# The loads of the routed rows issued by ACT, two blocks ahead, in the experts of a vision layer with attention and mixture of experts

## The diff under test

SP keeps the weight loads and no longer issues row loads. ACT issues the row loads of block s in the round in which it copies out the turned rows of block s-2. It reads their offsets from a row `off_row` that DVE fills with one more copy once the table is there. ACT's three steps of the experts move from lags 0, 1, 2 to 2, 3, 4. SP's first three blocks of weights no longer have a wait for the dispatch among them.

```diff
-            def load_rows(s, v, u, tiles):
-                wait(sp, S["x_turned_e"], s - RING + 1)
-                wait(sp, S["act_ready"], s - RING + 1)
-                settled(sp, S["sp_settled"])
-                for i in range(2):
-                    sp.dma_start(xe[:, u, i, :], sent[bass.ds(tiles[i][0], P), :]).then_inc(rows_in[u], 16)
...
-            load_weights(0, 0, 0, first[0])
-            sp.wait_ge(S["pads_out"], 16 * (EXPERTS + 1))
-            for u in range(2):
-                sp.wait_ge(rows_sent[u], 16 * TOPK * (TILES // 2))
-            load_rows(0, 0, 0, first[0])
-            for s in range(1, AHEAD):
+            for s in range(AHEAD):
                 load_weights(s, 0, s, first[s])
-                load_rows(s, 0, s, first[s])
...
-                tiles = entries(nc, ENG.SP, table_rows(s))
-                load_rows(s, v, u, tiles)
-                load_weights(s, v, u, tiles)
+                load_weights(s, v, u, entries(nc, ENG.SP, table_rows(s)))
...
-            walk(act, BLOCKS, [(xeT_out, 0), (silu, 1), (aeT_out, 2)], RING)
+            def load_rows(s, v, u):
+                if isinstance(s, int) and s == 0:
+                    act.wait_ge(S["slots_set"], 1)
+                    act.wait_ge(S["pads_out"], 16 * (EXPERTS + 1))
+                    for k in range(2):
+                        act.wait_ge(rows_sent[k], 16 * TOPK * (TILES // 2))
+                row = off_row[0:1, 4 * s:4 * s + 4] if isinstance(s, int) else off_row[0:1, bass.ds(4 * s, 4)]
+                _, offs = nc.values_load_multi_w_load_instructions(
+                    row, engines=(ENG.Activation,), min_val=0, max_val=SPARE, skip_runtime_bounds_check_because=CLAMPED)
+                wait(act, S["x_turned_e"], s - RING + 1)
+                wait(act, S["act_ready"], s - RING + 1)
+                settled(act, S["act_settled"])
+                for i in range(2):
+                    act.dma_start(xe[:, u, i, :], sent[bass.ds(offs[i], P), :]).then_inc(rows_in[u], 16)
+
+            walk(act, BLOCKS, [(xeT_out, 2), (load_rows, 0), (silu, 3), (aeT_out, 4)], RING)
...
+                offs = table[:, :].rearrange("a (n c) -> a n c", c=T_COLS)[:, :, T_OFF]
+                then(dve.tensor_copy(off_row[:, :].rearrange("a (s n) -> a s n", n=4)[:, :, 0:2], offs[:, 0:2 * BLOCKS].rearrange("a (s n) -> a s n", n=2)))
```

More of the change, by code:

```diff
@@ L199, in program @@
         minus_half = sb("minus_half", [P, 1])
-        names = ("steps_settled pool_settled pe_settled sp_settled consts_in weights_in tok_w_in small_in late_in "
+        names = ("steps_settled act_settled pool_settled pe_settled sp_settled consts_in weights_in tok_w_in small_in late_in "
                  "half_set wtg_ready wtg_mean wtg_centred bias_mm tok_bias_ready xi_exp xi_rec bias_set "
@@ L286, in program @@
         table = sb("table", [1, 2 * P * T_COLS], I32)
+        off_row = sb("off_row", [1, BLOCKS * 4], I32)
         slot_row = sb("slot_row", [1, (BLOCKS + DOWN) * 4], I32)
@@ L467, in _ @@
             pool.memset(slot_row[:, :], 0)
+            pool.memset(off_row[:, :], 0)
             pool.memset(counts[:, 0, :], 0.0).then_inc(S["counts_start"], 1)
```

## The program it belongs to

```python
comb = jnp.zeros((T, E), x.dtype).at[jnp.arange(T)[:, None], topk_i].add(topk_w)
h = jax.nn.silu(jnp.einsum('th,eih->eti', x, eg_w)) * jnp.einsum('th,eih->eti', x, eu_w)   # H=256, INTER=128
routed = jnp.einsum('eti,ehi,te->th', h, ed_w, comb)
return (shared + routed).reshape(B, S, H)
```

## The kernel as it stood

| | |
|---|---|
| time, median of 3 (lowest to highest) | 767.42 us (765.82 to 767.51) |
| the profiled execution: its time, its span | 765.4 us, 763.5 us |
| mean granted clock of TensorE | 0.948 of full speed |
| PE, DVE, ACT, POOL busy | 635.7, 448.4, 301.1, 421.1 us |
| queue q1 (SP's loads), q0 (indirect DMAs), q10 | 88.96, 36.83, 7.08 MB |

### Profiler output for the unedited kernel

How to read it: one execution, slowest core, us unless ns; L and a number is a source line. 1 busy time by engine, 2 the same in 40 slices (tenths; PEclk the granted TensorE clock), 3 DMA queues, 4 the chain that set the end, 5 groups by cost and what they waited for, 6 DMA issues and landing times.

```text
span 763.5 us, 18231 instructions
## 1 busy us (share of the span) xinstructions
PE 635.7 (83%) x4372; PEld 525.8 (69%) x4373; DVE 448.4 (59%) x1611; ACT 301.1 (39%) x634; POOL 421.1 (55%) x495
## 2 busy tenths in 40 slices
PE   4788879999987787776735999999999999996585
PEld 3576656787765676665624878888888888885453
DVE  2655537888874887788761444544544545454474
ACT  0012145565553756666512333333333333331022
POOL 2455536667670477777770555655555555566231
PEclk9899999999997989999877999999999999999698
DMA  9667516655553234432224576676776655553894
GB/s 315 199 206 227 179 63 181 173 147 138 142 143 108 84 126 133 130 124 104 98 105 124 178 233 211 201 234 205 217 222 194 200 175 162 160 166 104 290 390 194
DMA packets 85816, 133.36 MB, mean 175 GB/s; under 512 B 13584, under 2 KB 65040, under 8 KB 85776
## 3 DMA queue, kind: packets, MB, share of 16 engines
q1 hardware_dynamic: 64560, 88.96, 39.6%
q0 software_dynamic: 13440, 36.83, 13.1%
q10 hardware_dynamic: 7776, 7.08, 2.7%
HBM read 134.21 MB, written 54.83 MB: 248 GB/s over the span
## 4 chain that ended last, share of the span: by engine, by line
SPq 27%; issue 26%; PE 18%; POOL 12%; DVE 6%; DMA 4%; ACT 4%; ACTq 1%; POOLq 0%; DVEq 0%
SPq L428 8%; SPq L420 7%; SPq L103 6%; PE bank L1094 3%; PE bank L1228 3%; POOL dispatched_rows L524 3%; POOL shared L504 3%; POOL rs L475 3%; PE bank L1287 3%; DMA xe<-dispatched_rows 2%; ACT dsp L646 2%; SPq L375 2%; PE bank L1132 1%; POOL sc L512 1%; PE bank L1110 1%
## 5 line engine op out<-in xcount | busy, mean ns | idle before, releaser
L534 POOL DMA_INDIRECT expert_rows<-shared,ids x172 | 164.9, 959 | 138.6 <-DVE shared L1053 107.7
L1287 PE MATMUL bank<-shared,pr 128*128 x688 | 164.1, 382 | 0.0
L1287 PEld LDWEIGHTS bank<-shared,pr 128*128 128x128 f32 x688 | 125.1, 192 | 13.8
L1043 DVE TENSOR_SCALAR kept_ids<-xe,lowest,cst 128x1 uint32<-128x1 uint32 x172 | 39.2, 269 | 156.4 <-ACT pr L661 147.3
L524 POOL DMA_INDIRECT dispatched_rows<-dsp,desti x108 | 106.1, 982 | 32.5 <-issue 32.5
L475 POOL TENSOR_TENSOR rs<-ve,minus_half 128x1 f32<-128x1 f32 x72 | 43.8, 610 | 117.2 <-DVE ve L728 115.5
L655 ACT ACTIVATE pr<-bank 128x512 f32<-128x512 f32 x86 | 51.4, 597 | 98.8 <-PE bank L1265 98.7
L1303 PE MATMUL bank<-shared,pr 128*128 x344 | 88.4, 380 | 0.0
L661 ACT ACTIVATE pr<-bank 128x256 f32<-128x256 f32 x86 | 33.0, 384 | 99.7 <-PE bank L1287 99.7
L1265 PE MATMUL bank<-cst,xe 128*128 128x128 f32 x344 | 53.4, 278 | 15.6 <-DMA xe<-dispatched_rows 15.6
L1265 PEld LDWEIGHTS bank<-cst,xe 128*128 128x128 f32 x344 | 42.3, 143 | 28.7 <-issue 11.9
(11 more groups left out here) (168 smaller groups left out, 1194.8 us busy)
## 6 DMA issues: line engine op xcount, KB each, us to landing
shared<-w_moe SPq DMA_DIRECT2D x172, 384.0 KB
xe<-dispatched_rows SPq DMA_DIRECT2D x172, 129.0 KB
shared<-expert_rows SPq DMA_DIRECT2D x18, 768.0 KB, 6.2
dispatched_rows<-xe SPq DMA_DIRECT2D x65, 129.0 KB, 3.0
shared<-patches_t SPq DMA_DIRECT2D x18, 384.0 KB, 3.4
shared<-patches SPq DMA_DIRECT2D x18, 384.0 KB, 4.0
shared<-v_rows SPq DMA_DIRECT2D x96, 72.0 KB
expert_rows<-shared,ids POOLq DMA_INDIRECT x172
```

Source lines behind the costliest of these rows:

```text
L534: pool.indirect_dma_start(ys, bass.IndirectOffsetOnAxis(ap=ids2[:, u, i:i + 1], axis=0), ye[:, u, i, :], None).then_inc(y_sent[u], 16)
L1287: last = pe.matmul(banks[2 + u % 2][:, i * 2 * INTER:(i + 1) * 2 * INTER], xeT[:, u % 2, i, c, :], w[:, c * 2 * INTER:(c + 1) * 2 * INTER] ...
```

## Timing with the edit

Run time went down by 0.64%.

The changed kernel takes 761.26 us, the median of 20 runs (758.24 to 766.63), against 766.67 us for the kernel before, also 20 runs (762.80 to 769.42). The ratio is 0.9936, with a 95% interval from 0.9919 to 0.9953: 5.4 us faster between the medians. The profiled execution has a span of 759.5 us, before 763.5 us.

What follows compares the result with a forecast made beforehand. The prediction took PE to bound the expert blocks, with SP nearly as full. A gain of 5 us there and perhaps 1 us from earlier weights, less about 0.3 us for the DVE copy, gave 762 us, between 755 and 775.

Steps and rivals of the forecast that it cites:

- PE bounds the stage, with SP nearly as full: Expert blocks: PE sets the pace, its transposes of neighbouring blocks 3.25 us apart; SP's table reads and loads nearly fill SP.
- PE's 3.25 us a block as the floor: Expert blocks: at 3.25 us each, 75 blocks take 243.8 us, 6.2 us under 250; over 86 blocks at most 7 us.
- Five microseconds taken from it: Expert blocks: a gain of 5 us, chosen between 4.8 us by PE's idle time alone and at most 7 us.
- 0.3 us for an added copy: DVE: the extra copy costs about 0.3 us.
- The term for the blocks: Expert blocks: the 5 us taken as the gain over 86 blocks.
- the next term: First weights: issued before the dispatch is waited for, a gain of perhaps 1 us.
- Weights issued before the dispatch is waited for, 1 us: First weights, on SP: issued before the wait for the dispatch, a gain of perhaps 1 us.
- A queue in which the rows do not stand behind the weights: Row loads of the expert blocks: they get a queue not behind weights; no size of its own.
- three reasons: Expert blocks: some 1.2 us a block off SP, a row queue not behind weights, rows issued nearly two blocks ahead.
- ACT pays 1.7 us, and the issue about fits: ACT, each block: 1.7 us of reads and issues about fits into 1.13 us idle before silu and the 0.6 us copy.
- the slower case: ACT: nothing overlaps, 3.4 us or more a block sets the pace, 8.6 us over 86 blocks, about 776 us; slower 0.24.
- Two blocks ahead: Row loads: issued nearly two blocks before use instead of barely one, so a late SP stops PE less; no separate size.

## Review

### Why the prediction held, and where single steps of it did not

**The main cause.** The change made the kernel 5.4 us faster (ratio 0.9936, 0.9919 to 0.9953) because it took two loads and their waits off SP's instruction queue. Before, SP spent about 3.3 us a block on reading the table and issuing loads (its row issues for the 86 blocks ran from 405.6 to 687.5 us), where PE needs 3.25 us for its matmuls, so SP set the pace and the rows came late now and then. One more read of the table on SP, of 0.53 us, made the kernel before 49.2 us slower (767.23 to 816.44 us, one run each) and left the changed kernel at 760.87 us. Making SP issue one row load a block in place of two, with nothing moved to ACT, brought the stretch from the first turn to the last down from 282.1 to 274.6 us.

**PE bounds the stage, with SP nearly as full.** So the prediction read the kernel before. That order was wrong by a little: between 440 and 700 us SP's lines made up 58% of the chain of waits, and the added read went into the time whole, so it was SP that bounded the stage and PE that was nearly as full. The forecast came through this unharmed, as it took the 3.25 us of PE only as what is left afterwards.

**PE's 3.25 us a block as the floor.** The prediction read 3.33 us a block, took PE's undisturbed period of 3.25 us as what is left, and put the gain between 4.8 and 7 us. The stretch fell from 282.1 to 276.0 us, 6.1 us, and in a repeat of each kernel from 282.9 to 276.7 us, 6.2 us; in the chain of waits between 600 and 630 us the matmuls now follow each other without a gap. That step held.

**Five microseconds taken from it.** The prediction took 5 us of the range and 1 us for weights issued earlier, less 0.3 us for an added copy, and said 762 us. Measured were 761.26 us and, between the medians, 5.4 us. The term for the blocks was 1 us too small in the profiled pair, and the next term was 1 us too large. That the two cancel in the sum is luck.

**Weights issued before the dispatch is waited for, 1 us.** This step failed. From the first issue of a row load to the first turn it took 3.7 us before (405.6 to 409.3) and 3.8 us after (406.9 to 410.7), and PE's wait ahead of that turn was 10.6 us in both. The first rows, not the weights, are what the first turn waits for. Nor did the wait for the dispatch hold SP in the kernel before: its first two weight issues took from 404.41 to 405.26, and its first row issue, behind that wait, began at 405.61.

**A queue in which the rows do not stand behind the weights.** The prediction named this as one of three reasons. It was not needed. With both in SP's queue and one row issue a block instead of two, the stretch was 274.6 us, shorter than that of the changed kernel. Nor does the separate queue shield the rows. SP, freed, sends weights ahead faster: between 440 and 450 us its queue moved 1.96 MB, all of it weights, where it moved 0.94 MB of weights and rows before, and the core as a whole moved 351 GB/s instead of 174. Rows issued then took 5.15 us, while the longest landing in the chain of the kernel before, between 440 and 700 us, was 3.56 us. That the weights made them late is read from this coincidence; no run tests it. The windows of 10 us, first before, then after (busy time of PE, weight load, DVE, ACT, POOL, the granted clock, the share of the DMA engines, GB/s):

```profile
440.00:450.00 10.00, 10.00 (x57) 8.75 (x56) 4.93 (x19) 3.87 (x10) 5.73 (x6) 1.00 0.59 174
```

```profile
440.00:450.00 10.00, 9.29 (x52) 7.87 (x51) 4.91 (x18) 3.77 (x9) 5.87 (x7) 1.00 1.01 351
```

```profile
443.23 5.15 DMA xe<-dispatched_rows
448.50 0.65 PE bank L1269 x4
```

The Trainium skill, page "DMA: Bandwidth & Descriptors", section "Issuing engines are not separate DMA queues", says that loads from different engines run on the same 16 DMA engines and interleave, and that issuing from several saves only the issue time. The traces agree: what the change saved was SP's issue time, and the rows on ACT's queue landed no sooner, after 3.0 us by the median in both kernels. The page adds that the issue time is usually small beside the load; here the two issues took 0.89 us beside a landing of about 3 us, and that was enough to matter.

**ACT pays 1.7 us, and the issue about fits.** The prediction carried SP's time over to ACT and hoped that part of it would hide. The cost was smaller and hid whole. ACT reads 4 values in 0.31 us, where SP read 8 in 0.54 us, does so while its copy runs, and issues two loads in 0.84 us: from 612.4 to 613.86, 1.5 us of its queue. Silu still waits for the matmuls, 1.14 us against 1.13 us before. So the slower case, ACT setting the pace near 776 us, did not come about. The margin is narrow, 0.17 us from the end of the issues to silu at 614.03.

**Two blocks ahead.** The prediction named the earlier issue, nearly two blocks ahead, beside the freed SP and did not weigh them. In the traces the rows issued at 612.25 were turned at 615.75, 3.5 us later, before, and those issued at 613.02 at 618.08, 5.1 us or 1.6 periods later, after. The lead matters: with SP as free as in the changed kernel but the loads moved behind ACT's other two steps, the period was 3.41 us and the kernel took 773.37 us (one run). The earlier issue with SP as full as before was not run; how much of the 5.4 us each of the two gave stays open.

A limit of the evidence: the kernel with both halves of a block loaded from the same rows, the control for the run with one issue, was already 3 us faster than the kernel before (762.20 us). Its SP had one register operation less a block, and its row issues took 277.1 us instead of 281.9 us. This fits an SP that sets the pace, but no run tested it by itself.

### What to carry to other kernels

An engine that only issues loads can be the pace-setter without any busy time in the profile. Here the queue of SP made up 58% of the chain of waits in the expert stage, while SP had no busy time. Add up such an engine's reads into registers, register operations and issues for one round of the loop, and compare that sum with the period of the busiest engine. When it is close, move issues to an engine whose queue can run them under its own work, at the place in its round that leaves the load more than its landing time.

When a read is added to test such a queue, its values must be used, and the trace must show the count of reads; otherwise the run tests nothing. A control, too, has to be looked at for the work that it takes from the queue: here one register operation less a block came with a stretch 3.7 us shorter.

### What the runs showed of the hardware

A read of 8 table entries into registers took 0.53 us on SP, and of 4 entries 0.31 us on ACT (medians). Two reads in a row on SP did not overlap (0.52 us from 604.28, then 0.76 us from 604.83), and 83 added ones cost 49.2 us.

One DMA that reads the same 128 rows twice into 256 rows of the tile took 0.39 us to issue, two DMAs of 128 rows 0.36 us each: twice the bytes in one DMA cost 0.03 us more to issue.

ACT's queue read registers while its copy of 0.60 us ran, and issued two loads (0.84 us) while the next activation, silu, waited for its matmuls as before (1.14 us of idle time against 1.13 us).
